# Two-megabyte mask transfers, h2 in place and one y buffer in a fused adaLN, attention and FFN kernel

## The edit

The mask ring becomes twelve slots, loaded in three units of four slots (each partition takes four neighbouring mask rows, 16 KB). To make room, h2 is summed in its place in the large h2t buffer instead of a buffer of its own, x1 is made in x (in place) instead of in y, and one y serves all pairs. So x of pair m can be loaded only when x1 of pair m-2 is in DRAM, and its load moves to step 6 of the pair m-2. The integer weights come in two halves, into y and into a ring slot. The loads at the start, and a few operations there, change places.

```diff
-R = 10
+R = 12
+UNIT = 4
-        y = [sb(f"y{q}", [P, L], F32) for q in range(2)]
-        h2 = sb("h2", [P, L], F32)
+        y = sb("y", [P, L], F32)
...
+        x_pair2 = over("h2t", "x_pair2", [P, L], F32, 13 * 4 * L)
+        w_words = [over("y", "w_words0", [P, KC // 2, L // 4], I32),
+                   over("ring", "w_words1", [P, KC // 2, L // 4], I32, W1_SLOT * 4 * L)]
...
             def load_mask(u):
-                wait(sp, sign_used, 2 * u + 2 - R)
-                i = 2 * u % R
-                sp.dma_start(ring_i[:, i:i + 2, :], mask_units[u]).then_inc(mask_in[u % (R // 2)], 16)
+                wait(sp, sign_used, UNIT * (u + 1) - R)
+                i = UNIT * u % R
+                sp.dma_start(ring_i[:, i:i + UNIT, :], mask_units[u]).then_inc(mask_in[u % (R // UNIT)], 16)
...
+            load_w(0)
             load_mask(1)
-            load_w(0)
-            load_mask(2)
...
             load_w(1)
             load_w(2)
-            load_mask(3)
             load_w(3)
...
             load_w(4)
-            load_mask(4)
+            load_mask(2)
             load_w(5)
...
-                    if t < CHUNKS and s % 2 == 1:
-                        load_mask(t // 2)
+                    if t < CHUNKS and s % UNIT == UNIT - 1:
+                        load_mask(t // UNIT)
...
             def evac_y(m, src=ab):
                 act.wait_ge(y_mm, m + 1)
-                wait(act, x1_stored[m % 2], 16 * (m // 2))
+                wait(act, x1_sb, m)
...
             def scaled_other_part(b):
                 act.wait_ge(sign_used, KC * b + KC)
-                wait(act, ht_mm, 2 * (b // 2))
-                nc.scalar.activation(h2[r, :].rearrange("p (n c) -> p n c", n=2), dif[b % 2][other_rows],
+                nc.scalar.activation(h2_of(b // 2)[r, :].rearrange("p (n c) -> p n c", n=2), dif[b % 2][other_rows],
...
             def load_x(pair):
-                wait(act, x1_sb, pair - 1)
-                act.dma_start(x[pair % 2][:], x_rows[pair]).then_inc(x_in_s[pair % 2], 16)
+                if pair > 2:
+                    act.wait_ge(x1_stored[pair % 2], 16 * (pair // 2))
+                act.dma_start(x_of(pair)[:], x_rows[pair]).then_inc(x_in_s[pair % 2], 16)
...
             def store_x1(n):
                 act.wait_ge(xb_sb, n + 1)
-                act.dma_start(x1_dram[n], y[n % 2][:]).then_inc(x1_stored[n % 2], 16)
+                act.dma_start(x1_dram[n], x_of(n)[:]).then_inc(x1_stored[n % 2], 16)
...
             convert(0)
+            load_x(2)
+            exponentials(0)
             evac_y(1, lin)
-            exponentials(0)
+            xt_high(0)
             weights_high(0)
-            xt_high(0)
-            load_x(2)
...
-                    if s == 12 and p + 3 < PAIRS:
-                        load_x(p + 3)
+                    if s == 6 and p > 0 and m < PAIRS:
+                        load_x(m)
...
-                    nc.vector.tensor_tensor(y[n % 2][:], x[n % 2][:], y[n % 2][:], ALU.add).then_inc(general, 1)
+                    nc.vector.tensor_tensor(x_of(n)[:], x_of(n)[:], y[:], ALU.add).then_inc(general, 1)
```

More of the change, by code:

```diff
@@ L29 @@
 CHUNKS = PAIRS * STEPS
-R = 10
+R = 12
+UNIT = 4
 LEAD = 2
 X1_KEPT = PAIRS - 2
+W1_CHUNK = CHUNKS - 12
+W1_SLOT = W1_CHUNK % R
 GAP = 104.0
@@ L79, in adaln_attn_ffn @@
     out_rows = out.rearrange("(n a) c t -> n (a c) t", a=2)
-    mask_units = mask.rearrange("b (u p k) o -> (b u) p k o", k=2, p=P)
+    mask_units = mask.rearrange("b (u p k) o -> (b u) p k o", k=UNIT, p=P)
     x1_dram = nc.dram_tensor("x1_scratch", (X1_KEPT, P, L), F32, kind="Internal").ap()
@@ L145, in adaln_attn_ffn @@
         both = over("odd", "both", [P, 1], BF16, 32 * 8)
[L148 to L152, removed]
+        fwd_in = over("h2t", "fwd_in", [P, 2 * QT], F32, 15 * 4 * L)
+        inv_in = over("h2t", "inv_in", [P, 2 * TAU], F32, 14 * 4 * L)
+        x_pair2 = over("h2t", "x_pair2", [P, L], F32, 13 * 4 * L)
+        warm = over("h2t", "warm", [P, HALF], BF16, 12 * 4 * L)
+        w_words = [over("y", "w_words0", [P, KC // 2, L // 4], I32),
+                   over("ring", "w_words1", [P, KC // 2, L // 4], I32, W1_SLOT * 4 * L)]
         w_bf_a = over("xs0", "w_bf_a", [P, KC // 2, L], BF16)
@@ L170, in w_bf, with w_i8, x_of, h2_of @@
             return w_bf_a[:, k, :] if k < KC // 2 else w_bf_b[:, k - KC // 2, :]
+        def w_i8(k):
+            return w_words[k // (KC // 2)][:].bitcast(I8)[:, k % (KC // 2), :]
+        def x_of(pair):
+            return x_pair2 if pair == 2 else x[pair % 2]
+        def h2_of(pair):
+            return h2t[:, pair].rearrange("p k r -> p (k r)")
         def x1_of(pair):
-            return y[pair - X1_KEPT][:] if pair >= X1_KEPT else back[:, pair, :]
+            return x[pair - X1_KEPT][:] if pair >= X1_KEPT else back[:, pair, :]
         tok_in, fwd_land, inv_land, eye_in, const_in, bias_in = map(
@@ L180, in adaln_attn_ffn @@
         w_in = [sem(f"w_in{k}") for k in range(KC)]
-        mask_in = [sem(f"mask_in{i}") for i in range(R // 2)]
+        mask_in = [sem(f"mask_in{i}") for i in range(R // UNIT)]
         x1_stored = [sem("x1_stored0"), sem("x1_stored1")]
-        wq_in, scale_in = sem("wq_in"), sem("scale_in")
+        wq_in, scale_in = [sem("wq_in0"), sem("wq_in1")], sem("scale_in")
         x1_back = [sem(f"x1_back{i}") for i in range(X1_KEPT)]
@@ L268, in _ @@
                         sp.wait_ge(x1_sb, PAIRS)
-                        sp.dma_start(w_words[:], wqt).then_inc(wq_in, 16)
+                        sp.dma_start(w_words[0][:], wqt[:, 0:KC // 2, :]).then_inc(wq_in[0], 16)
+                    if s == 5 and p == LAST:
+                        sp.wait_ge(sign_used, W1_CHUNK + 1)
+                        sp.dma_start(w_words[1][:], wqt[:, KC // 2:KC, :]).then_inc(wq_in[1], 16)
             sp.wait_ge(lin_mm, PAIRS)
@@ L298, in cond_y @@
                 for i in range(2):
-                    mm = pe.matmul(dst[:, i, :], cond[m % 2][:], x[m % 2][:, i * HALF:(i + 1) * HALF], start=True, stop=True)
+                    mm = pe.matmul(dst[:, i, :], cond[m % 2][:], x_of(m)[:, i * HALF:(i + 1) * HALF], start=True, stop=True)
                 mm.then_inc(y_mm, 1)
@@ L333, in transpose_x1 @@
                         k = 4 * half + c
-                        mm = pe.transpose(quarters(half)[:, c, :], y[n % 2][:, 2 * P * (k // 2) + k % 2:2 * P * (k // 2 + 1):2], eye[:])
+                        mm = pe.transpose(quarters(half)[:, c, :], x_of(n)[:, UNIT * P * (k // UNIT) + k % UNIT:UNIT * P * (k // UNIT + 1):UNIT], eye[:])
                     mm.then_inc(xt_mm, 1)
@@ L340, in transpose_h2 @@
                     k = 4 * half + c
-                    mm = pe.transpose(quarters(bank)[:, c, :], h2[:, k * P:(k + 1) * P], eye[:])
+                    mm = pe.transpose(quarters(bank)[:, c, :], h2t[:, o, k, :], eye[:])
                 mm.then_inc(ht_mm, 1)
@@ L450, in _ @@
                     k = 4 * half + c
-                    mm = pe.transpose(quarters(half)[:, c, :], h2[:, k * P:(k + 1) * P], eye[:])
+                    mm = pe.transpose(quarters(half)[:, c, :], h2t[:, LAST, k, :], eye[:])
                 mm.then_inc(ht_mm, 1)
@@ L481, in evac_y @@
                 act.wait_ge(y_mm, m + 1)
-                wait(act, x1_stored[m % 2], 16 * (m // 2))
-                nc.scalar.activation(y[m % 2][:].rearrange("p (n c) -> p n c", n=2), src[:], ACT.Copy).then_inc(y_sb, 1)
+                wait(act, x1_sb, m)
+                nc.scalar.activation(y[:].rearrange("p (n c) -> p n c", n=2), src[:], ACT.Copy).then_inc(y_sb, 1)
             def evac_folded(n):
@@ L519, in convert @@
                 if t < CHUNKS and not by_dve(t):
-                    act.wait_ge(mask_in[t // 2 % (R // 2)], 16 * (t // R + 1))
+                    act.wait_ge(mask_in[t // UNIT % (R // UNIT)], 16 * (t // R + 1))
                     nc.scalar.activation(ring[:, t % R, :], ring_i[:, t % R, :], ACT.Copy, scale=2.0, bias=-1.0)\
@@ L535, in integer_weights @@
             def integer_weights(k):
-                act.wait_ge(wq_in, 16)
-                nc.scalar.activation(w_bf(k), w_i8[:, k, :], ACT.Copy).then_inc(wq_act, 1)
+                act.wait_ge(wq_in[k // (KC // 2)], 16)
+                nc.scalar.activation(w_bf(k), w_i8(k), ACT.Copy).then_inc(wq_act, 1)
             def load_x(pair):
-                wait(act, x1_sb, pair - 1)
-                act.dma_start(x[pair % 2][:], x_rows[pair]).then_inc(x_in_s[pair % 2], 16)
+                if pair > 2:
+                    act.wait_ge(x1_stored[pair % 2], 16 * (pair // 2))
+                act.dma_start(x_of(pair)[:], x_rows[pair]).then_inc(x_in_s[pair % 2], 16)
             def store_x1(n):
                 act.wait_ge(xb_sb, n + 1)
-                act.dma_start(x1_dram[n], y[n % 2][:]).then_inc(x1_stored[n % 2], 16)
+                act.dma_start(x1_dram[n], x_of(n)[:]).then_inc(x1_stored[n % 2], 16)
             load_x(0)
@@ L552, in _ @@
             act.wait_ge(y_mm, 1)
```

(47 more changed lines are left out.)

## The computation

```python
# x (32, 64, 1024) f32; mask (32, 1024, 1024) int32; "pair" = two batches = 128 rows
y    = einsum('bct,bcd->bdt', x, cond_weights[itok])         # condition
x1   = x + autocorrelation_attention(y)                      # top-6 lags, softmax, rolled sums
sign = 2 * mask - 1
h2   = x1 @ W.T + b + einsum('bsi,bio->bso', x1, sign) * coeff
q    = clip(round(h2 / x_scale), -127, 127)                  # x_scale = max|h2| over everything / 127
out  = x1 + (bf16(q @ w_int.T) * bf16(x_scale * w_scale) + bias)
```

## Where the time went without the edit

| | |
|---|---|
| median of 3 runs | 477.82 us (476.87 to 477.9) |
| the profiled execution, its own time | 478.96 us |
| its span in the trace | 477.2 us |
| granted TensorE clock, mean | 0.988 |
| TensorE busy | 455.7 us (96%) |
| VectorE / ScalarE busy | 310.0 us (65%) / 310.9 us (65%) |
| DMA | 173.07 MB, mean 363 GB/s |

### One profiled run, no edit

The page is one execution under the profiler, slowest core; times in us unless marked ns, Lnnn a source line. Parts: engine busy times, 40 slices in busy tenths (PEclk is TensorE's granted clock), DMA queues, the critical chain, the costliest instruction groups (busy, mean ns, idle before and its releaser), DMA issues.

```text
span 477.2 us, 5921 instructions
## 1 busy us (share of the span) xinstructions
PE 455.7 (96%) x2088; PEld 318.1 (67%) x2088; DVE 310.0 (65%) x449; ACT 310.9 (65%) x384; POOL 2.8 (1%) x12
## 2 busy tenths in 40 slices
PE   6877999999999999999999999999999989999996
PEld 2444777777686868686868686777777868444442
DVE  1566666666666666666657575758484755778885
ACT  1668585858676767676767667676768566356662
POOL 2000000000000000000000000000000000000000
PEclk9959999999999999999999999999999999999999
DMA  8999999999999999999999999999999893883334
GB/s 298 364 415 421 391 380 416 413 415 401 413 391 418 405 401 367 423 408 410 408 404 403 412 373 424 384 423 399 419 396 354 326 380 127 334 359 145 153 155 177
DMA packets 32123, 173.07 MB, mean 363 GB/s; under 512 B 6226, under 2 KB 6354, under 8 KB 15570
## 3 DMA queue, kind: packets, MB, share of 16 engines
q1 hardware_dynamic: 27330, 156.27, 82.1%
q10 hardware_dynamic: 4752, 16.32, 8.7%
HBM read 156.85 MB, written 15.73 MB: 362 GB/s over the span
## 4 chain that ended last, share of the span: by engine, by line
PE 85%; DVE 6%; DMA 5%; ACT 1%; issue 1%; SPq 0%; DVEq 0%
PE dif L358 21%; PE lin L375 13%; PE lin L376 12%; PE lin L377 12%; PE ab L299 5%; PE dif L471 5%; DVE h L782 4%; DMA ring_i<-in_mask 3%; PE ab L334 3%; PE ab L341 3%; PE ab L471 3%; PE lin L471 3%; PE dif L290 2%; DMA cond<-in_cond_w 1%; PE dif L463 1%
## 5 line engine op out<-in xcount | busy, mean ns | idle before, releaser
L358 PE MATMUL dif<-ring,xs 128*128 128x512 f32 x512 | 175.0, 424 | 6.4 <-DVE ring L768 3.3
L521 ACT ACTIVATE ring<-ring_i 128x1024 fp32r<-128x1024 int32 x160 | 162.8, 1051 | 21.9 <-DMA ring_i<-in_mask 21.5
L358 PEld LDWEIGHTS dif<-ring,xs 128*128 128x128 f32 x512 | 89.9, 191 | 34.0 <-ACT ring L521 8.6
L375 PE MATMUL lin<-w_hi,xw 128*128 128x512 f32 x256 | 102.4, 400 | 2.5 <-DVE h L782 2.5
L376 PE MATMUL lin<-w_lo,xw 128*128 128x512 f32 x256 | 101.0, 394 | 0.0
L377 PE MATMUL lin<-w_hi,xs 128*128 128x512 f32 x256 | 100.5, 393 | 0.0
L768 DVE TENSOR_SCALAR ring<-ring_i 128x1024 fp32r<-128x1024 int32 x96 | 64.2, 683 | 6.3 <-DMA ring_i<-in_mask 5.9
L375 PEld LDWEIGHTS lin<-w_hi,xw 128*128 128x128 f32 x256 | 48.3, 189 | 18.9 <-DVE h L782 8.6
L377 PEld LDWEIGHTS lin<-w_hi,xs 128*128 128x128 f32 x256 | 48.4, 189 | 11.0
L376 PEld LDWEIGHTS lin<-w_lo,xw 128*128 128x128 f32 x256 | 48.3, 189 | 10.5
L528 ACT ACTIVATE h<-dif,coef 64x1024 f32<-64x1024 f32 x31 | 34.5, 1113 | 15.5 <-PE ab L341 12.2
(11 more groups left out here) (99 smaller groups left out, 433.8 us busy)
## 6 DMA issues: line engine op xcount, KB each, us to landing
ring_i<-in_mask SPq DMA_DIRECT2D x128, 1024.0 KB, 8.4
x<-in_x ACTq DMA_DIRECT2D x16, 512.0 KB, 7.8
x_scratch<-y ACTq DMA_DIRECT2D x14, 512.0 KB, 7.6
back<-x_scratch SPq DMA_DIRECT2D x14, 512.0 KB, 10.5
out<-back SPq DMA_DIRECT2D x14, 512.0 KB, 2.6
w_raw<-in_w2t SPq DMA_DIRECT2D x8, 512.0 KB, 15.4
w_words<-in_wqt SPq DMA_DIRECT2D x1, 1024.0 KB, 8.2
cond<-in_cond_w SPq DMA_DIRECT2D x32, 16.0 KB, 7.5
```

What stands on the lines that cost most here:

```text
L358: mm = pe.matmul(dif[par][:, i, :], lhs, ring[:, t % R, i * HALF:(i + 1) * HALF], start=(c == 0), stop=(c == KC - 1))
L375: pe.matmul(lin[:, i, :], xw[:, k, :], w_hi[:, k, cols], start=(k == 0), stop=False)
L521: nc.scalar.activation(ring[:, t % R, :], ring_i[:, t % R, :], ACT.Copy, scale=2.0, bias=-1.0)\
```

## Expected

TensorE was taken to set the pace mid-run, with the DMA engines just as full. The sum was 477.8 - 1 + 1 (gain and loss at the start), about 477.8 us, range 474 to 489.

## On the chip

Change in run time: +0.63%.

The changed kernel takes 480.96 us (median; 478.2 to 484.19) against 477.75 us, a ratio of 1.0063 with a 95% interval of 1.0047 to 1.0078: slower by some 3 us. Its profiled execution took 484.19 us, the longest of its runs, so what is lost in this trace (5.2 us) is more than in the median (3.2 us). Every ratio in this document compares fast runs, and two slow ones of the experiments, of 910.76 us (two rows throughout) and 784.8 us (64 partitions), are not in the ratios.

What follows compares the result with a forecast made beforehand.

Steps and rivals of the forecast that it cites:

- TensorE sets the pace at 23.5 us a pair: Middle of the run: TensorE's operations stand end to end, about 23.5 us a pair; larger packets hardly shorten it.
- Bytes, order of work and the room in flight (eight rows) stay: Within the pairs: no bytes go away, eight rows stay in flight, order is kept; no gain or loss counted.
- the 1 us lost at the start: At the start: condition weights queue behind 2 MB instead of 1 MB, fourth unit usable only whole; 1 us lost.
- The wait for the h2 transposes: ScalarE's wait, 12.2 us in all, goes away; it is off TensorE's chain.
- The start, 1 us gained and 1 us lost: At the start: a conversion (1.06 us) leaves the chain, against later condition weights and a unit usable only whole.
- The last weight slice: At the start: replaces the 16.22 us wait for mask rows ending at 40.65, with the same twelve rows ahead.
- the prediction had one fewer: Start chain: one conversion of 1.06 us was to drop out.
- The tail, unchanged: From 388 us: TensorE end to end in both kernels, no change counted.
- The way to slower that was named: Activation queue: store and x load at 11 us each lose some 0.8 us in 13 pairs, 488 us; slower 0.42.

## Review

### Why the prediction was wrong

The main cause of the slowdown, 480.96 us against 477.75 us, is that the 2 MB unit of four mask rows landed too late for its first row, which could be converted to signs only when the whole unit was there. This happened in seven of thirteen pairs of the profile, in five of them to the unit for steps 8 to 11, and TensorE waited. In the profiled execution the pairs lost 5.24 us in all, the whole difference of the spans, and ScalarE's waits for the mask rose from 21.5 to 67.8 us. With each unit as two transfers of two rows, each row converted after its own transfer and the slots still released by fours, the kernel ran at a ratio of 1.001 (0.9988 to 1.0032) instead of 1.0063 (1.0047 to 1.0078), these waits fell to 12.5 us, and the pairs lost nothing.

How much of the loss the rule makes (no row before the whole unit) and how much the form of the transfer is not settled for the changed kernel. The same two transfers of two rows with the rule kept ran at 1.0016 (0.9994 to 1.0038), within noise of the kernel without it, although ScalarE waited 66.9 us for the mask: their units landed earlier, and the pairs of the profile lost 1.34 us. The rule by itself is shown to cost time only with a slower form: with units as transfers of three rows and one, giving it up moved the ratio from 1.0139 to 1.0061.

Point by point:

- TensorE sets the pace at 23.5 us a pair, and larger packets can't shorten that: right. The pairs that didn't stall took 23.45 to 23.51 us.
- Bytes, order of work and the room in flight (eight rows) stay, so the larger transfers were put at nothing within the pairs: this is the step that failed. The count of rows was right, but eight rows in two pieces are not eight rows in four pieces: a piece needed 10.3 us to land instead of 8.4 us (medians), and the pairs of the profile lost 5.24 us. The prediction counted that a unit is usable only whole once, in the 1 us lost at the start; it holds for every unit. A unit for steps 8 to 11 is issued when the last row of the pair before has been used (148.82 us in one pair), lands 10.8 us later, and its first row is wanted by ScalarE 2.5 us earlier than that. Of the units for steps 8 to 11 in pairs 2 to 13, the five that cost time landed 10.6 to 10.8 us after issue, the other seven 8.4 to 10.3 us. With two transfers of two rows, each row after its own, the first of the two landed 6.6 to 8.0 us after issue, in time for the first row: five conversions then stood end to end in that pair.
- The wait for the h2 transposes goes and lies off the chain: right, 12.2 us of it went and bought nothing.
- The start, 1 us gained and 1 us lost, so no change: the outcome was right, the first addition came at 59.56 us, before at 59.61 us, but the terms were not, so the zero is in part luck. The last weight slice did lead the chain, but its wait ended 5.2 us earlier than the one for the mask before (35.44 us against 40.65 us), and four conversions stood behind it where there had been one; the prediction had one fewer. The tail, unchanged: right, from the last addition to the end of the span 90.9 us in both.
- The way to slower that was named, store, then load of x, then product in the activation queue: it wasn't that. The store landed in 4.5 us instead of 7.6 us, the load took 9.0 instead of 7.8 us, and with x loaded three pairs ahead the kernel stayed at 1.0084 (1.0056 to 1.0112). Once in the profile, in pair 6, the chain ran through that store: it took 10.99 us, and the wait for it and the issue of the load held ScalarE until 183.90 us. But the mask unit that ScalarE needed next landed at 183.72 us, so no more than 0.2 us of that pair's loss of 0.8 us was the store's. The kernel with two-row transfers throughout kept the x load and the store as they are and lost nothing (0.9995). That slower had the largest chance (0.42) thus rested on a path that did not make it slower.

What stays open: among kernels with four rows as the piece, the form of the transfers moved the ratio from 1.0016 (two transfers of 1 MB, packets of 8 KB) over 1.0051 (one of 2 MB, packets of 8 KB) to 1.0139 (1.5 MB and 0.5 MB). In these three ScalarE waits 67 to 78 us for the mask. In the profiled executions, one of each, the units for steps 8 to 11 were complete 9.3 us, 9.8 us and 10.2 us after their issue (medians of pairs 2 to 13), in the order of the ratios; the changed kernel, at 1.0063, stands between the last two with 10.1 us. A few tenths of a microsecond in the landing decide whether ScalarE's wait reaches TensorE. Why the landing differs so was not shown; neither packet length nor the number of transfers alone accounts for it. Open too is where the kernel with three rows and one, without the rule, loses its 0.6%: its profiled execution, the fastest, lost nothing in the pairs.

### What to carry to other kernels

A ring is described by two sizes: what may be in flight, and the piece that must be complete before its first element can be used. If the consumer is fed just in time (here ScalarE waited 0.2 to 0.9 us for the mask, mostly twice a pair, even before the change), a larger piece can cost up to the difference in landing time (here 10.3 us against 8.4 us), though bytes and slots in flight stay the same. When a transfer is made larger, compare its issue-to-landing time with the time from its release to its first use in the tightest stretch of the loop, and if a unit is to be released whole, load it as parts that each signal on their own.

### What the runs showed of the hardware

Transfers to 64 partitions ran at little more than half the rate: with the units loaded as two transfers of 64 partitions the DMA engines showed a share of 1.02 at 229 GB/s, where transfers to 128 partitions moved 390 to 406 GB/s, and the kernel took 773.68 us. The Trainium skill, in "SBUF — State Buffer", section "Door 1: The DMA port swizzle", says that partitions 0 to 63 lie behind only half of the ports, so that a tile of 64 partitions gets about half the bandwidth. The 229 GB/s agree if the two transfers of a unit, one for either half, were served one after the other, which this run does not show by itself.

Packets of 16 KB did not raise the rate: 390 and 400 GB/s in two windows of 100 us, at DMA shares of 0.98 and 0.99, against 403 and 406 GB/s at 1.01 with packets of 8 KB before. By share that is about 400 GB/s in both, as far as a kernel can tell whose pace TensorE sets. The Trainium skill, in "DMA: Bandwidth & Descriptors", section "Rules for kernel authors", asks for 128 partitions and at least 1 MiB a transfer for bandwidth. The transfers of 1 MB before the change met that, and with 2 MB no run here was faster.
